# Four-block transformer on one core: the third block's per-token attention in groups of 4 tokens instead of 8

### What is the reference?

```python
def _attention(x, qkv_w, qkv_b, proj_w, proj_b):      # layer 2
    n, t, d = x.shape                                  # 4, 512, 288
    scale = DH ** (-0.5)
    qkv = x @ qkv_w + qkv_b
    qkv = qkv.reshape(n, t, 3, H, DH)                  # H = 16, DH = 18
    q, k, v = (qkv[:, :, 0], qkv[:, :, 1], qkv[:, :, 2])
    attn = jnp.einsum('nthd,ntkd->nthk', q * scale, k)
    attn = jax.nn.softmax(attn, axis=-1)
    out = jnp.einsum('nthk,ntkd->nthd', attn, v)
    out = out.transpose(0, 2, 1, 3).reshape(n, t, d)
    return out @ proj_w + proj_b
...
    x = x + gate_msa[:, None, :] * _attention(_modulate(_layernorm(x), shift_msa, scale_msa), ...)
    x = x + gate_mlp[:, None, :] * _mlp(_modulate(_layernorm(x), shift_mlp, scale_mlp), ...)
```

### What does the change do?

Layer 2 now takes 4 tokens x 16 heads as 64 rows: scores are 64x64, with 4 mask rows. Two such blocks stand above each other in a PSUM bank (partitions 0 to 63 and 64 to 127, `half`), made by the two column halves of TensorE, and eight beside each other, so a bank of 512 columns now holds 16 blocks of 64x64 where it held 4 of 128x128. The first pass takes two row quarters and two column halves at a time, the second four row quarters and two column halves, with four banks a step. The weighting contracts over 64 rows (row halves) and 64 columns instead of 128 and 128. The number of VectorE and ScalarE tiles in the two passes falls from 16 each to 8 each per sequence; their size stays 128x512. The second pass waits for both halves of the maxima.

Besides: the attention of layer 2 uses all 8 banks as its ring; the next item's rows in layer 2 are turned (`turn_x`) at the end of the feed-forward loop (after the last `fc1` of the item before) and no longer between the score passes; the start of `mid` in the weave moves from 4000 to 8000 (14000 for i = 11) of the planner's ns; the fourth layer's first query and key loads (i = 12) are put with its projection instead of after it, and a small copy into the key tile (`ks1`) goes.

```diff
@@ -26,10 +26,10 @@
 NSC = 3 * NHT
 
 PE_NS = {"fc1": 1650, "fc2": 400, "proj": 930, "v": 930, "v2": 930, "qk": 1650, "turnx": 500, "turno": 500,
-         "s1": 230, "s2": 450, "av": 230, "no": 500, "rows": 350, "qk2": 1650, "s1b": 900, "s2b": 900, "av2": 1400, "no2": 500, "rt": 3100}
+         "s1": 230, "s2": 450, "av": 230, "no": 500, "rows": 350, "qk2": 1650, "s1b": 1700, "s2b": 3000, "av2": 2500, "no2": 500, "rt": 3100}
 MID_NS = (3500, 800, 600)
 S1_NS = (5000, 400, 3000)
-MID_AT = (0, 0, 4000)
+MID_AT = (8000, 14000)
 QK_LAND = 12000
 STK_LAND = 16000
 ST_LAND = 14000
@@ -44,6 +44,7 @@
 RING_A = (0, 1, 7)
 RING_B = (0, 1, 4, 5)
 RING_B2 = (4, 0, 5, 1)
+RING_A2 = (0, 1, 2, 3, 4, 5, 6, 7)
 
 QK_TILES = [(0, 7, 0, 0, 7 * D), (0, 7, 1, C + 2 * D, 7 * D), (7, 14, 0, 7 * D, 7 * D),
             (7, 14, 1, C + 9 * D, 7 * D), (14, 16, None, 14 * D, 4 * D)]
@@ -311,7 +312,7 @@
         qk_at[i, grp] = pe[0]
         put("qkin", i, p0, p1, grp, outs, s2_done[3 if i == 12 else p1 // 2 - 1])
 
-    at_end = (0, 12)
+    at_end = (0,)
 
     def proj_qk2(i):
         for t in range(5):
@@ -357,9 +358,6 @@
                     yield
                 qk_in(i, 2, 4, 1, outs[3])
         if i == 12:
-            while s2_at[0] < (11, 3):
-                yield
-            qk_in(12, 0, 2, 0, tuple(qw))
             return
         if i:
             while s2_at[0] < (i - 1, 3):
@@ -513,49 +511,47 @@
     def s1b_steps(i):
         for u in range(2):
             maxima = []
-            for z in range(4):
+            for st in range(2):
                 while not hurry[0] and pe[0] < stk_at[i] + STK_LAND:
                     yield
                 bks = (ring(), ring())
-                put("s1b", i, u, z, bks, qk_n[u])
+                put("s1b", i, (2 * u, 2 * u + 1), st, bks, qk_n[u])
                 for x in range(2):
-                    put("s1b_max", i, 2 * u + x, z, bks[x], os_free[0])
+                    put("s1b_max", i, 2 * u + x, st, bks[x], os_free[0])
                 maxima += bks
                 yield
             put("rows2", i, u, m2_wait[0], maxima)
-            m_n[u] += 2 * 16
+            m_n[u] += 4 * 16
             m2_wait[0] = (u, m_n[u])
             mrow[u] = m_n[u]
 
     def at2_steps(i):
+        exps = {}
+        for st in range(2):
+            bks = [ring() for _ in range(4)]
+            put("s2b", i, (0, 1, 2, 3), st, bks, (mrow[0], mrow[1]))
+            for qt in range(4):
+                put("s2b_exp", qt, st, bks[qt], pb_free[qt // 2])
+                exps[qt, st] = bks[qt]
+            yield
+        for g in range(4):
+            s2_done[g] = bks[3]
+        s2_at[0] = (i, 3)
         for u in range(2):
-            exps = []
-            for z in range(4):
-                bks = (ring(), ring())
-                put("s2b", i, u, z, bks, mrow[u])
-                for x in range(2):
-                    put("s2b_exp", x, z, bks[x], pb_free[x])
-                exps.append(bks)
-                yield
-            if u:
-                for g in range(4):
-                    s2_done[g] = bks[1]
-                s2_at[0] = (i, 3)
-                if i == 11:
-                    put("ks1", bks[1])
-            for x in range(2):
-                bk = ring()
-                put("av2", i, 2 * u + x, bk, [bks[x] for bks in exps], vr[0])
-                pb_free[x] = (full[bk[0]], bk[1] + 1)
-                v_done[0] = bk
-                put("os", i, 2 * u + x, bk, os_free[0])
+            bks = (ring(), ring())
+            put("av2", i, u, bks, {k: v for k, v in exps.items() if k[0] // 2 == u}, vr[0])
+            pb_free[u] = (full[bks[1][0]], bks[1][1] + 1)
+            v_done[0] = bks[1]
+            for half in range(2):
+                put("os", i, u, bks[half], os_free[0])
                 yield
                 turned = ring()
-                put("no2", i, 2 * u + x, bk, turned, pb_free[2] if u + x == 0 else None)
+                put("no2", i, half, u, bks[half], turned, pb_free[2] if half + u == 0 else None)
                 os_free[0] = turned
                 yield
-            sw[u] += 16
-            put("scr", i, u, turned)
+        for sub in range(2):
+            sw[sub] += 16
+            put("scr", i, sub, turned)
         n_ot[0] += 1
         n_otr[0] += 1
         if i == 11:
@@ -688,6 +684,8 @@
             new = fc1(x) if x < nu else None
             settle(wait_lo)
             wait_lo = new
+            if x == nu - 1:
+                last_fc1[0] = i
             yield
             step_bg(1)
             if x >= LAG:
@@ -706,8 +704,11 @@
                     next(side, None)
                     last[n] = pe[0] + gap
 
+    last_fc1, turned_early = [-1], set()
+
     def pre(i):
-        yield from turn_x(norm_of[i], i % 2, i // 4, 0, i % 4)
+        if i not in turned_early:
+            yield from turn_x(norm_of[i], i % 2, i // 4, 0, i % 4)
         yield from proj_qk2(i) if i // 4 == 2 else proj_qk(i)
 
     def mid(i):
@@ -736,6 +737,11 @@
         if i + 1 < NI:
             gates(i + 1, 0)
             yield
+        if (i + 1) // 4 == 2:
+            while last_fc1[0] < i - 1:
+                yield
+            yield from turn_x(norm_of[i + 2], i % 2, (i + 2) // 4, 0, (i + 2) % 4)
+            turned_early.add(i + 2)
 
     ahead()
     put("x", 0)
@@ -765,7 +771,7 @@
                 nxt = itertools.chain(norm(1), nxt)
             if i + 1 < NI and (i + 1) // 4 != 2:
                 stream.append(s1_steps(i + 1))
-            ring_of[0] = RING_0 if L == 2 else RING_A
+            ring_of[0] = RING_A2 if L == 2 else RING_A
             if 0 < i < NI - 2:
                 bg.insert(0, stats_ahead(i + 2))
             if L == 2:
@@ -796,8 +802,7 @@
                 else:
                     proj_v(i + 1)
                 if i == 11:
-                    for p0, p1, grp in ((2, 4, 1), (4, 8, 2)):
-                        qk_in(12, p0, p1, grp, tuple(qw))
+                    qk_in(12, 4, 8, 2, tuple(qw))
                     qkd_free[0] = tuple(qk_n)
             m = mid(i)
         else:
@@ -812,7 +817,7 @@
         if i == 0:
             weave(m, ((side, 0, 0), (back, 0, 0)))
         if i:
-            weave(ffn_steps(i - 1), ((m, MID_NS[kind], MID_AT[kind]), (side, S1_NS[kind], 0)))
+            weave(ffn_steps(i - 1), ((m, MID_NS[kind], MID_AT[i == 11] if L == 2 else 0), (side, S1_NS[kind], 0)))
         weave(m, ((side, S1_NS[kind], 0),))
         finish_bg(1000)
         if b == 3 and L < 3:
...
@@ -1009,7 +1014,7 @@
                     (a[:, 0, :], wl[0]), (a[:, 1, :], wl[1]), (a[0:rows, 4, :], wlast[0:rows])]
 
         def cols(t_, i, qt, rows, j):
-            return view(t_[:, :, :], 32 * qt, i % 2 * H * 128 + j, [(1, rows, True), (16, 128, False)])
+            return view(t_[:, :, :], 32 * qt, i % 2 * H * 128 + j, [(1, rows, True), (32, 64, False)])
 
         def sp_program(e):
             w = Waits(e)
...
@@ -1122,26 +1125,27 @@
                     w.wait_ge(s_vt1, 1)
                     if i % 4:
                         w.wait_ge(full[done[0]], done[1] + 1)
-                    for s_ in range(8):
-                        e.dma_start(
-                            bass.AP(VF.tensor, VF.offset + s_ * VF.ap[0][0], [[8 * VF.ap[0][0], 16], [V1, 64], [1, D]]),
-                            bass.AP(vtd.tensor, vtd.offset + s_ * 64 * C, [[D, 16], [C, 64], [1, D]])).then_inc(s_vr, 16)
+                    for s_ in range(4):
+                        for half in range(2):
+                            e.dma_start(
+                                bass.AP(VF.tensor, VF.offset + (64 * half + s_) * VF.ap[0][0],
+                                        [[4 * VF.ap[0][0], 16], [V1, 64], [1, D]]),
+                                bass.AP(vtd.tensor, vtd.offset + (2 * s_ + half) * 64 * C, [[D, 16], [C, 64], [1, D]])
+                                ).then_inc(s_vr, 16)
                 elif kind == "rows2":
                     i, u, _, _ = a
                     w.wait_ge(s_m2, 2 * (i - 8) + u + 1)
                     for qt in (2 * u, 2 * u + 1):
-                        e.dma_start(view(QS[:, :, :], 32 * qt + D + 8, i % 2 * H * 128, [(1, 1, True), (16, 128, False), (1, 16, False)]),
-                                    M2[:, 0, qt * 16:qt * 16 + 16]).then_inc(s_m[u], 16)
-                elif kind == "ks1":
...
@@ -1308,11 +1312,11 @@
                     w.wait_ge(full[bk], n + 1)
                     e.copy(XN[:, q, 0:C], PS[bk][:, 0:C]).then_inc(free[bk], 1)
                 elif kind == "s2b_exp":
-                    x, z, (bk, n), old = a
+                    qt, st, (bk, n), old = a
                     if old is not None:
                         w.wait_ge(*old)
                     w.wait_ge(full[bk], n + 1)
-                    e.activation(PB[x][:, z, :], PS[bk][:, :], ACT.Exp, scale=SCALE).then_inc(free[bk], 1)
```

(103 more changed lines are left out.)

10 lines of the change are left out of this document (4 added, 6 removed).

### What does the profiler show before the change?

One profiled execution on the slowest core, in us unless ns is written; L12 is line 12 of the kernel. 1 busy time (PEld: TensorE's weight loads), 2 busy tenths in 40 slices (PEclk: granted clock), 3 DMA queues, 4 the chain that ended last, 5 costly groups with the idle time before them and its releaser, 6 DMA issues.

```text
span 2510.1 us, 36691 instructions
## 1 busy us (share of the span) xinstructions
PE 2265.3 (90%) x14312; PEld 1661.8 (66%) x14312; DVE 1461.9 (58%) x2965; ACT 1059.9 (42%) x1677; POOL 509.5 (20%) x499
## 2 busy tenths in 40 slices
PE   7978998889889998989799998999999998899999
PEld 5343787558766885678365657788888755464648
DVE  4675268757774877487647653362435475755633
ACT  2534314352335234423526373443334263547463
POOL 3120034404420443143210101031210000200001
PEclk8676889899979988999989999797878899899999
DMA  5240322241223222322221304224040312021100
GB/s 156 73 126 21 102 64 73 59 122 53 80 64 95 63 65 63 103 79 65 85 72 33 92 18 59 64 56 98 21 94 16 106 33 80 28 84 60 47 11 20
DMA packets 199914, 169.69 MB, mean 68 GB/s; under 512 B 54098, under 2 KB 158842, under 8 KB 199738
## 3 DMA queue, kind: packets, MB, share of 16 engines
q1 hardware_dynamic: 193166, 154.64, 22.3%
q0 software_dynamic: 6576, 12.71, 1.8%
HBM read 126.09 MB, written 40.12 MB: 66 GB/s over the span
## 4 chain that ended last, share of the span: by engine, by line
PE 59%; DVE 25%; ACT 7%; issue 4%; DMA 2%; POOL 2%; SPq 1%; ACTq 0%; POOLq 0%; DVEq 0%
PE PSA L1803 12%; PE PSA L1818 11%; DVE MX L1459 7%; PE PSA L1709 6%; DVE FH L1350 4%; PE PSA L1599 4%; PE PSA L1686 4%; PE PSA L1699 4%; PE PSA L1656 4%; ACT PB L1298 4%; DVE HH L1578 3%; PE PSA L1727 2%; PE PSA L1738 2%; PE PSA L1622 2%; PE PSA L1668 2%
## 5 line engine op out<-in xcount | busy, mean ns | idle before, releaser
L1459 DVE TENSOR_REDUCE MX<-PSA 128x1 f32<-128x512 f32 x768 | 489.1, 682 | 282.9 <-PE PSA L1686 279.7
L1818 PE MATMUL PSA<-FH,HH 128*128 128x288 f32 x2016 | 470.9, 325 | 25.6 <-DVE HH L1578 25.6
L1803 PE MATMUL PSA<-A,FH 128*128 128x256 f32 x2520 | 453.5, 296 | 25.4 <-DVE FH L1350 20.3
L1334 ACT ACTIVATE HF<-PSA 128x512 f32<-128x512 f32 x252 | 150.2, 596 | 742.3 <-PE PSA L1803 597.4
L1298 ACT ACTIVATE PB<-PSA 128x1024 f32<-128x1024 f32 x384 | 371.3, 1027 | 140.1 <-PE PSA L1699 139.1
L1803 PEld LDWEIGHTS PSA<-A,FH 128*128 128x128 f32 x2520 | 373.2, 199 | 49.2 <-DVE FH L1350 29.4
L1818 PEld LDWEIGHTS PSA<-FH,HH 128*128 128x128 f32 x2016 | 332.8, 199 | 89.6 <-issue 45.2
L1207 POOL TENSOR_TENSOR X<-X,TM 128x288 f32<-128x288 f32 x176 | 155.5, 898 | 758.3 <-DVE TM L1523 758.3
L1818 PE MATMUL PSA<-FL,HH 128*128 128x288 f32 x1008 | 308.0, 306 | 0.0
L1202 POOL TENSOR_TENSOR FL<-ST,FH 128x544 fp32r<-128x544 f32 x171 | 247.6, 1449 | 261.5 <-DVE FH L1350 261.5
L1578 DVE TENSOR_TENSOR HH<-HF,HH 128x512 fp32r<-128x512 f32 x252 | 231.4, 918 | 109.0 <-ACT HH L1335 107.3
(11 more groups left out here) (161 smaller groups left out, 2744.3 us busy)
## 6 DMA issues: line engine op xcount, KB each, us to landing
qkd<-HH SPq DMA_DIRECT2D x48, 504.0 KB
ST<-in_L_cond_w SPq DMA_DIRECT2D x51, 432.0 KB
ST<-in_L_cond_w SPq DMA_DIRECT2D x102, 192.0 KB
QS<-qkd SPq DMA_DIRECT2D x88, 144.0 KB
KS<-qkd SPq DMA_DIRECT2D x88, 144.0 KB
QS<-qkd SPq DMA_DIRECT2D x144, 72.0 KB
KS<-qkd SPq DMA_DIRECT2D x144, 72.0 KB
ST<-in_L_cond_w SPq DMA_DIRECT2D x153, 48.0 KB
```

The source lines that it names most:

```text
L1334: e.activation(HF[f][:, :], PS[bk][:, :], gelu)
L1459: e.reduce_max(MX[p // 2 % 2][:, col:col + 1], PS[bk][:, :], axis=AX.X).then_inc(free[bk], 1)
L1803: m = e.matmul(PS[bk][:, s_ * 256:(s_ + 1) * 256], r(w_), r(x_[:, half * 256:(half + 1) * 256]), start=(z == 0), stop=(z == 6))
L1818: m = e.matmul(PS[bk][:, 0:C], r(HH[u][:, c, tk]), r(w_), start=False, stop=(j == NCH - 1 and z == 2))
```

### What were the times without the change?

| | before |
|---|---|
| time, median of 3 runs | 2513.45 us (2508.41 to 2519.66) |
| profiled execution: time / span | 2511.96 us / 2510.1 us |
| TensorE matmul busy (PE) | 2265.3 us, 90% |
| TensorE weight load busy (PEld) | 1661.8 us, 66% |
| VectorE busy (DVE) | 1461.9 us, 58% |
| ScalarE busy (ACT) | 1059.9 us, 42% |
| GpSimd busy (POOL) | 509.5 us, 20% |
| first pass of layer 2 (L1727), matmul records | 512, from 1544.9 us to 1918.0 us |
| second pass of layer 2 (L1738), matmul records | 512, from 1584.2 us to 1956.1 us |
| weighting of layer 2 (L1750), matmul records | 512, from 1600.1 us to 1961.7 us |
| maxima of the first pass (L1487), VectorE | 64, median 683 ns |
| exponentials of the second pass (L1315), ScalarE | 64, median 595 ns |

### What happened to the run time?

Faster: a run takes 3.2% less time than it did.

| | before | after |
|---|---|---|
| time, median of 4 runs | 2515.64 us | 2432.68 us (2431.5 to 2435.6) |
| ratio | | 0.9675, 95% interval 0.965 to 0.970 |
| profiled execution's span | 2510.1 us | 2433.8 us |

All times here are medians of runs in the undisturbed state; of the kernel with its maxima and exponentials done twice, one run of four took 4909.7 us and is left out.

The account below looks back on a forecast made before the run. TensorE, busy 98% of a stretch in the third layer's middle, sets the pace; 9 us saved per sequence, 36 for four, plus perhaps 4 elsewhere, takes 2513 to about 2473 us, range 2438 to 2510.

Parts of the forecast that it names:

- the sum: Third layer: 8 us second pass, about 3 first, minus 2 weighting: 9 us per sequence, 36 for four; elsewhere perhaps 4.
- First score pass: Third layer's attention: 16 us per sequence as before on two quarters, about 9 if column halves overlap; about 3 saved.
- Second score pass: Third layer's attention: now on four row quarters, it takes half, about 8 us instead of 16 per sequence.
- The floor of 34 ns a record: First score pass, if column halves overlap: lowest time per record, from the weighting's 32 records in 1.08 us.
- The weighting: Third layer's attention: 4.3 to 7.7 us before, 8 to 9 after, giving back 1 to 4 us, 2 in the sum.
- VectorE and ScalarE stand beside the path: Third layer: maxima and exponentials fall from 16 to 8 tiles per sequence, but those engines mostly stand beside the path.
- The early turn and the fourth layer's loads, together 4 us: Turning next rows inside the feed-forward, at a higher clock, and the fourth layer's earlier loads add perhaps 4 us.
- The way to slower: No overlap, fixed cost near 80 ns a record, wait for maxima: 13 us per sequence more, about 2565 us; slower 0.11.

### Why was the prediction wrong in its size?

The direction and the bound (TensorE sets the pace of the third layer) were right. A tile here is one part of TensorE (row quarter or half x column half or quarter) that a small product uses. The measured time, 2432.7 us, lies 5 us under the range because three terms of the sum were sized too small: both score passes, for how cheap narrow products become when more tiles work at once, and the weighting, whose cost was even given the wrong sign. They were forecast to save 36 us of TensorE's time and saved 90.3, of which some 18 came back as idle time, for which the sum had no term.

**The main cause of the 83 us** is that the three groups of small fp32 products in the third layer take 66.0 us of TensorE instead of 156.3, with eight tiles at work in the second score pass and four in the first, where two worked before. With the products of the change kept and only their order set so that two tiles work at once, the kernel took 2510.6 us, 0.9974 of before (0.9945 to 1.0003): the whole gain was gone. By the parts of the 90 us: the smaller products with two tiles at once save 24 us (129.6 to 105.4 in the two passes), the further tiles 54 (105.4 to 51.6), the weighting 12 (26.7 to 14.4, most of it with the clock, as told below). This holds for TensorE's own time. In the order with two tiles its other work also ran about 26 us longer, at a mean granted clock of 0.78 against 0.89, so it was 78 us slower than the kernel after and not 54 alone; the parts do not add up across whole kernels.

- **First score pass.** The prediction put 3 us saved per sequence, between nothing (only the row quarters overlap) and 7. Measured: 66.7 to 33.0 us over four sequences, 8.4 us each. The column halves do overlap. With them issued one after the other the pass took 55.1 us, so 5.5 us of the 8.4 come from the overlap and 2.9 from the smaller products; that the new products cost as much as before while only two quarters work was too high as well.
- **Second score pass.** Put at 8 us saved per sequence, from four quarters working; measured 11.1 (62.9 to 18.6 us over four). With quarters alone alternating it took 27.7 us, so smaller products on four quarters give 8.8 us and the column halves the other 2.3. That the 8.8 lie near the forecast 8 is partly luck: with two tiles at work the pass took 50.3 us, so 3.2 us of them come from the smaller products, which the forecast had put at nothing, and 5.7 from the second pair of quarters.
- **The floor of 34 ns a record.** This was the step that failed outright. It was read from the old weighting, 32 records in 1.08 us, and used as a floor for the new products too. It was only the spacing of products that stream 128 columns through four tiles. After the change a record of the second pass comes every 18 ns and one of the weighting every 14.
- **The weighting.** Forecast to cost 2 us more per sequence, for twice the records at that floor; it costs 3.1 us less (26.7 to 14.4 us over four). Most of that is the clock. Before, 11 of its 16 bursts ran at a granted clock of 0.50 and took 1.93 us, the other 5 at 1.00 and took 1.08; after, all 8 ran at 1.00. Had all 16 taken 1.08 us, it would have been 17.3 us, so of the 12.3 saved 9.4 go with the clock and 3.0 with the products and their order (an estimate from these bursts). Issued one row half after the other, a burst at the full clock took 2.03 us instead of 1.79, so about 1.9 of the 3.0 come from the alternating row halves. The forecast had the old cost as 4.3 to 7.7 us by the clock, and it was 6.7; the new cost of 8 to 9 is what failed, at 3.6.
- **VectorE and ScalarE stand beside the path.** Mostly right, but not free: with each maximum and exponential done twice the kernel took 2448.2 us, 13 to 16 us more, for 38 us more of busy time on those engines.
- **The early turn and the fourth layer's loads, together 4 us.** The turn is worth more: undone alone, the kernel took 2453.3 us, 16 to 20 us more, and TensorE sat idle 9.6 us longer in the third layer, in waits for other engines in and around the shortened attention. After the attention of the last item in the third layer the kernel is 5.7 us shorter than before. That may be the fourth layer's earlier loads, but they were not tested alone, and kernels with the same code there differed by up to 4 us in that part (540.4 to 544.6 us).
- **What was given back.** The prediction had no term for new idle time. TensorE's idle time in the third layer rose from 20.2 to 38.2 us; 12.9 us of it are waits of the turns for ScalarE's normed rows.
- **The way to slower** (a fixed cost near 80 ns a record and no overlap) did not occur: with only two tiles at work the score passes still gave 49 to 54 ns a record.

That tiles run side by side is also what the Trainium skill says, "TensorEngine Tiling (Array Packing)", section "Tiling Modes": different tiles can load weights and multiply in parallel. The trace agrees, with 54, 27 and 18 ns a record for two, four and eight tiles.

### What carries over to other kernels?

Small products on TensorE are priced by tile, not by record: take the spacing of records in a burst, multiply it by the number of tiles that the order of issue alternates over, and expect a product with half the rows and columns to take half of it or less (about 250 ns per tile at 128 columns, about 100 at 64, both with two tiles at work). Where a group's bursts follow the clock, as the weighting's did, compare bursts at the same granted clock before putting a gain down to the products. A floor read from a burst is a floor only if neither its width nor its number of tiles can change. When attention products shrink, let the innermost loops run over row groups and column groups before they come back to the same tile. And when a stage gets shorter, move the steps that it used to hide, since they will show.

### What did the runs show of the hardware that was not expected?

- **Time per tile grows far less than the number of tiles.** For 64-column fp32 score products, spacing times tiles: 2 quarters 2 x 54 = 108 ns and, in the second pass, 2 x 49 = 98; 2 halves of one quarter 2 x 49 = 98; 4 quarters 4 x 27 = 108; 2 quarters x 2 halves 4 x 32 = 129; all 8 tiles 8 x 18 = 145. For the 128-column ones of before, 2 x 123 to 2 x 130, about 250. These figures count the whole of a burst's last record, which weighs more in a short burst. Without it (an estimate: burst less 0.28 us, over its records less one) they are 100 and 94, 94, 100, 111 and 128 ns. So going from two tiles to eight costs about a third more per tile and still pays.
- **Column halves of the same row quarter overlap as well as different row quarters** (49 ns against 49 to 54 ns a record). In that order 32 records in a row write one PSUM bank, and with two quarters at work they alternate between two banks, at the same 49 ns; so it is not the alternation of banks that gives the rate.
- **The score passes did not follow TensorE's clock, and the weighting did.** In the kernel before, a first-pass burst inside the feed-forward took 2.09 us for 16 records, where four transposes beside it took 0.60 us; a second-pass burst took 2.11 us for 16, with four transposes at 1.11 us. From its timeline:

```profile
1678.30 0.60 PE L1632 MATMUL PSA<-ID,XN 128*128 128x128 f32 x4
...
1693.31 1.11 PE L1632 MATMUL PSA<-ID,XN 128*128 128x128 f32 x4
1694.35 2.11 PE L1738 MATMUL PSA<-QS,KS 27*128 27x128 f32 x16
```

The transposes slow by nearly two, the ratio of the clock's two levels, and the passes do not. The small products of the kernel after behave the same way, in the windows view of two of its second-pass bursts: 128 records took 2.31 us at a granted clock of 1.00 and 2.37 us at 0.50.

```profile
1582.70:1585.10 2.40, 2.31 (x128) 2.17 (x128) 2.33 (x4) 1.74 (x3) 0.85 (x1) 1.00 0.00 0
...
1675.70:1678.00 2.30, 2.26 (x128) 2.21 (x128) 2.17 (x6) 1.09 (x1) 0.59 (x1) 0.50 0.00 0
```

The weighting of before, in contrast, took 1.08 us for 32 records at 1.00 and 1.93 us at 0.50. What limits the passes instead (how their strided rows are read, or the load of weights) was not tested.
- **Fewer tiles at work went with a lower mean granted clock in the third layer**: 0.89 with all tiles, 0.84 with the column halves in order, 0.81 with the quarters in order, 0.78 with two tiles. The number of tiles is not the whole of it: with all tiles and the turn undone it was 0.86. Why, these runs do not show.
